# Adding the natural block to the mirrored one: a VectorE add after the transposes, or a ScalarE copy before them

## The edit

ScalarE copies the natural block into the PSUM bank first (`seed_mirror`), and TensorE's transposes accumulate onto it (`start=False`). VectorE's `add_mirror` is gone. ScalarE's order now follows `tensor_order`: at the mirrored chunk c it seeds chunk c + 2. The wait for a free bank moves from TensorE to ScalarE, and the wait for the natural block's load from VectorE to ScalarE. The natural block's ring slot comes free at `seeded`. In the first batch the sigmoids are interleaved with the seeds, and one matmul opens each bank ahead (`open_bank`). The square root of the degrees goes from the end of ScalarE's step to the start of the next, behind the first two seeds.

```diff
+SEED_AHEAD = 2
...
                             if mirror_before:
                                 sp.wait_ge(mirrored, batch_before * NC + KB * unit_before + KB)
+                            elif row_before == col_before:
+                                sp.wait_ge(mirrored, batch_before * NC + KB * unit_before + 2 * h + 2)
                             else:
-                                sp.wait_ge(summed, batch_before * NC + KB * unit_before + 2 * h + 2)
+                                sp.wait_ge(seeded, batch_before * NC + KB * unit_before + 2 * h + 2)
...
-            def add_mirror(b, c):
...
-                dve.wait_ge(mirrored, b * NC + c + 1)
-                if k % 2 == 0:
-                    dve.wait_ge(w_landed[m % W_SLOTS][k // 2], 16 * (b * (NL // W_SLOTS) + m // W_SLOTS + 1))
...
-                    last = dve.tensor_tensor(bank, bank, w_pairs(m, k, first, KB), ALU.add)
-                last.then_inc(summed, 1)
...
-                dve.wait_ge(summed, b * NC + c + 1)
+                dve.wait_ge(mirrored, b * NC + c + 1)
...
+            def seed_mirror(b, c):
+
+                _, I, J, k, col0, width = CHUNKS[c]
+                m = LOAD_OF[I, J]
+                what, n, step_before = ring_before("chunk", c)
+                if what == "y":
+                    if has(b, 2):
+                        act.wait_ge(y_scaled, 2 * (b - 2) + n + 1)
+                elif what == "chunk":
+                    if due(count := (b - step_before) * NC + n + 1):
+                        act.wait_ge(s_ready, count)
+                elif what == "column sums":
+                    if due(count := b):
+                        act.wait_ge(col_copied, count)
+                elif due(count := b):
+                    act.wait_ge(deg_added, count)
+                if isinstance(b, int) and b == 0 and c < MIRROR_BANKS:
+                    act.wait_ge(banks_opened, c + 1)
+                if k % 2 == 0:
+                    act.wait_ge(w_landed[m % W_SLOTS][k // 2], 16 * (b * (NL // W_SLOTS) + m // W_SLOTS + 1))
+                bank, first = mirror[:, mirror_bank(c), 0:width], col0 // P
+                if first % 2 == 1:
+                    last = act.activation(bank[:, 0:P], w_pairs(m, k, first, first + 1), ACT.Copy)
+                    first += 1
+                if first < KB:
+                    last = act.activation(bank[:, P * first - col0:width].rearrange("p (h two q) -> p h two q", two=2, q=P),
+                                          w_pairs(m, k, first, KB), ACT.Copy)
+                last.then_inc(seeded, 1)
...
+                groups = GROUPS if has(b, 0) else END_GROUPS
+                if has(b, 0):
+                    for c in range(SEED_AHEAD if has(b, 1) else EARLY):
+                        seed_mirror(b, c)
+                if has(b, 1):
+                    root_degrees(p)
                 if has(b, 2):
                     copy_y(q, 0, NB)
-                for _, back_products in GROUPS if has(b, 0) else END_GROUPS:
+                for kind, item in tensor_order(has(b, 0), has(b, 1)):
+                    if kind == "mirror" and has(b, 1) and item + SEED_AHEAD < NC:
+                        seed_mirror(b, item + SEED_AHEAD)
+                    if kind == "mirror" and not has(b, 1):
+                        if item >= EARLY:
+                            seed_mirror(b, item)
+                        adjacency_weights(item)
...
             def turn_mirror(b, c):
...
+                pe.wait_ge(seeded, b * NC + c + 1)
                 for j in range(col0 // P, KB):
                     if k == 0 and j % 2 == 0:
                         pe.wait_ge(w_landed[m % W_SLOTS][j // 2], 16 * (b * (NL // W_SLOTS) + m // W_SLOTS + 1))
-                    last = pe.transpose(mirror[:, mirror_bank(c), P * j - col0:P * j - col0 + P],
-                                        w_pairs(m, j, k, k + 1), ident[:, :])
+                    last = pe.matmul(mirror[:, mirror_bank(c), P * j - col0:P * j - col0 + P],
+                                     w_pairs(m, j, k, k + 1), ident[:, :], is_transpose=True,
+                                     start=False, stop=j == KB - 1, skip_group_check=True)
                 last.then_inc(mirrored, 1)
```

More of the change, by code:

```diff
@@ L356, in propagate @@
         mirrored = sem("mirrored")
-        summed = sem("summed")
+        banks_opened = sem("banks_opened")
+        seeded = sem("seeded")
         s_ready = sem("s_ready")
@@ L490, in step @@
                     batch_before = b if m >= W_SLOTS else b - 1
-                    _, _, unit_before, mirror_before = LOADS[before]
+                    row_before, col_before, unit_before, mirror_before = LOADS[before]
                     for h in range(2):
@@ L616, in _ @@
             dve.wait_ge(scale_landed, 16)
-            def add_mirror(b, c):
-                _, I, J, k, col0, width = CHUNKS[c]
-                m = LOAD_OF[I, J]
-                dve.wait_ge(mirrored, b * NC + c + 1)
-                if k % 2 == 0:
-                    dve.wait_ge(w_landed[m % W_SLOTS][k // 2], 16 * (b * (NL // W_SLOTS) + m // W_SLOTS + 1))
[L625 to L632, removed]
-                    last = dve.tensor_tensor(bank, bank, w_pairs(m, k, first, KB), ALU.add)
-                last.then_inc(summed, 1)
             def times_a(b, parity, c):
                 u, I, J, k, col0, width = CHUNKS[c]
-                dve.wait_ge(summed, b * NC + c + 1)
+                dve.wait_ge(mirrored, b * NC + c + 1)
                 if isinstance(b, int) and b == 0:
@@ L748, in step @@
                     scale_x(p, 1 - parity)
-                if has(b, 0):
-                    add_mirror(b, 0)
                 for c in range(NC):
                     if has(b, 0):
-                        if c + 1 < NC:
-                            add_mirror(b, c + 1)
                         times_a(b, parity, c)
@@ L794, in _, with adjacency_weights @@
             act.wait_ge(table_loaded, 1)
-            for c, (_, I, J, k, _, width) in enumerate(CHUNKS):
+            def adjacency_weights(c):
+                _, I, J, k, _, width = CHUNKS[c]
                 act.wait_ge(a_logits, c + 1)
@@ L865, in step @@
                     return
+                groups = GROUPS if has(b, 0) else END_GROUPS
[4 more added lines that the diff above has]
+                    root_degrees(p)
                 if has(b, 2):
                     copy_y(q, 0, NB)
-                for _, back_products in GROUPS if has(b, 0) else END_GROUPS:
+                for kind, item in tensor_order(has(b, 0), has(b, 1)):
[5 more added lines that the diff above has]
+                        adjacency_weights(item)
+                    if kind == "group":
+                        turned_groups = [item + 1]
+                        if item == 0 and not has(b, 0):
+                            turned_groups = [0, 1]
+                    else:
+                        turned_groups = [0] if item == FIRST_TURNS_AT and has(b, 1) else []
+                    back_products = [product for g in turned_groups if g < len(groups) for product in groups[g][1]]
                     for _, _, _, blocks, n in back_products:
@@ L871, in step @@
                             copy_column_sums(b)
-                        if has(b, 1):
-                            copy_back(p, n, blocks)
+                        copy_back(p, n, blocks)
                         if n == COPY_Y_AT and has(b, 2):
@@ L890, in step @@
                                 end_store(p, 0)
-                if has(b, 0):
-                    root_degrees(b)
+                if has(b, 0) and not has(b, 1):
+                    copy_column_sums(b)
             all_steps(act, step)
@@ L909, in turn_u @@
                     last.then_inc(u_turned, 1)
+                for bank in range(2):
+                    open_bank(bank)
             def logits(c):
@@ L922, in logits, with open_bank @@
                           start=False, stop=True).then_inc(a_logits, 1)
+            def open_bank(bank):
+                pe.matmul(mirror[:, bank, :], ident_bf16,
+                          u_left_side.rearrange("p t g r -> p (t g r)")[:, 0:SB], start=True, stop=True)\
+                    .then_inc(banks_opened, 1)
             def turn_mirror(b, c):
@@ L943, in turn_mirror, with turn_into @@
                         pe.wait_ge(w_landed[m % W_SLOTS][j // 2], 16 * (b * (NL // W_SLOTS) + m // W_SLOTS + 1))
-                    last = pe.transpose(mirror[:, mirror_bank(c), P * j - col0:P * j - col0 + P],
-                                        w_pairs(m, j, k, k + 1), ident[:, :])
+                    last = pe.matmul(mirror[:, mirror_bank(c), P * j - col0:P * j - col0 + P],
+                                     w_pairs(m, j, k, k + 1), ident[:, :], is_transpose=True,
+                                     start=False, stop=j == KB - 1, skip_group_check=True)
                 last.then_inc(mirrored, 1)
+            def turn_into(bank, rows):
+                for k in range(KB):
```

(13 more changed lines are left out.)

## What the kernel has to compute

```python
Ws = 0.5 * (W + jnp.swapaxes(W, -1, -2))      # W is (8, 2048, 2048)
A = jax.nn.sigmoid(U @ U.T)                    # U is (2048, 16)
K = Ws * A[None, :, :]
deg = jnp.maximum(K.sum(axis=-1), EPS)
d = jax.lax.rsqrt(deg)
K = K * d[:, :, None] * d[:, None, :]
y = w_scale * jnp.einsum('bnm,bmc->bnc', K, x)
out = layernorm(x + y)
```

## The kernel as it stood

| | |
|---|---|
| time, median of three | 652.63 us |
| lowest of three | 645.53 us |
| span of the profiled execution | 643.2 us |
| TensorE matmul busy | 608.6 us (95%) |
| TensorE weight load busy | 340.1 us (53%) |
| VectorE busy | 420.1 us (65%) |
| ScalarE busy | 188.9 us (29%) |
| GpSimd busy | 330.0 us (51%) |
| HBM traffic over the span | 222 GB/s |
| mean granted TensorE clock | 0.961 |

### Profiler output for the unedited kernel

How to read it: one execution, slowest core, us unless ns; L and a number is a source line. 1 busy time by engine, 2 the same in 40 slices (tenths; PEclk the granted TensorE clock), 3 DMA queues, 4 the chain that set the end, 5 groups by cost and what they waited for, 6 DMA issues and landing times.

```text
span 643.2 us, 11900 instructions
## 1 busy us (share of the span) xinstructions
PE 608.6 (95%) x3558; PEld 340.1 (53%) x3558; DVE 420.1 (65%) x1135; ACT 188.9 (29%) x379; POOL 330.0 (51%) x296
## 2 busy tenths in 40 slices
PE   5799989999999999997999999998999998999994
PEld 4344355655556555654556555655556554655441
DVE  4766577675877487765977487755877486763122
ACT  4423232223222322223222322222222322224432
POOL 0654236462784368551794368651884368552200
PEclk9955699999999999999999999999999999999998
DMA  8879569865898679965898579875798579810100
GB/s 269 259 270 306 171 228 301 306 215 187 260 292 287 195 218 288 303 221 159 259 306 297 179 237 287 290 226 169 253 301 281 186 232 300 266 43 11 34 18 16
DMA packets 87565, 143.54 MB, mean 223 GB/s; under 512 B 5584, under 2 KB 21968, under 8 KB 87504
## 3 DMA queue, kind: packets, MB, share of 16 engines
q1 hardware_dynamic: 78992, 138.56, 67.1%
q10 hardware_dynamic: 8512, 4.20, 2.2%
HBM read 138.54 MB, written 4.19 MB: 222 GB/s over the span
## 4 chain that ended last, share of the span: by engine, by line
PE 86%; DMA 9%; DVE 2%; issue 2%; SPq 1%; ACT 0%; DVEq 0%
PE y L999 28%; PE mirror L944 25%; PE turned L986 16%; PE y L1004 8%; DMA w_ring<-in_adj_dram 8%; PE mirror L978 1%; PE mirror L955 1%; PE y L921 1%; PE y L919 1%; PE turned L921 1%; PE mirror L968 1%; PE turned L919 1%; DVE s_store L652 1%; DMA res<-in_L_gnn_U_dram 1%; SPq L507 1%
## 5 line engine op out<-in xcount | busy, mean ns | idle before, releaser
L583 POOL TENSOR_TENSOR colacc<-colacc,s_store 128x512 f32<-128x512 f32 (+3 forms) x221 | 235.9, 1068 | 117.4 <-DVE s_store L652 105.7
L829 ACT ACTIVATE back<-turned 128x512 f32<-128x512 f32 (+3 forms) x288 | 144.4, 525 | 374.3 <-PE turned L986 373.5
L633 DVE TENSOR_TENSOR mirror<-mirror,w_ring 128x512 f32<-128x512 f32 (+1 forms) x288 | 183.0, 638 | 92.1 <-PE mirror L944 79.5
L944 PEld LDWEIGHTS mirror<-ident,w_ring 128*128 128x128 f32 x1088 | 151.5, 208 | 144.3 <-issue 78.3
L999 PE MATMUL y<-s_store,x_scaled 128*64 128x512 f32 (+3 forms) x640 | 219.1, 553 | 0.0
L944 PE MATMUL mirror<-ident,w_ring 128*128 128x128 f32 x1088 | 197.7, 314 | 17.5 <-DMA w_ring<-in_adj_dram 8.9
L1004 PE MATMUL y<-back,x_scaled 128*64 128x512 f32 (+3 forms) x576 | 199.3, 535 | 0.0
L652 DVE SCALAR_TENSOR_TENSOR s_store<-mirror,a_store 128x512 f32<-128x512 f32 (+1 forms) x320 | 192.2, 602 | 2.5 <-PE y L1004 1.8
L986 PE MATMUL turned<-ident,s_store 128*128 128x128 f32 x960 | 141.2, 275 | 0.2
L986 PEld LDWEIGHTS turned<-ident,s_store 128*128 128x128 f32 x960 | 110.8, 143 | 34.4 <-ACT back L829 18.8
L574 POOL TENSOR_TENSOR colacc<-s_store 128x512 f32<-128x512 f32 (+1 forms) x32 | 36.5, 1142 | 120.5 <-DVE s_store L652 120.5
(11 more groups left out here) (71 smaller groups left out, 208.9 us busy)
## 6 DMA issues: line engine op xcount, KB each, us to landing
w_ring<-in_adj_dram SPq DMA_DIRECT2D x256, 512.0 KB, 6.8
x_in<-in_x_dram SPq DMA_DIRECT2D x8, 512.0 KB, 4.6
out_dram<-res ACTq DMA_DIRECT2D x7, 512.0 KB, 7.9
out_dram<-w_ring ACTq DMA_DIRECT2D x4, 128.0 KB, 1.9
res<-in_L_gnn_U_dram SPq DMA_DIRECT2D x1, 128.0 KB, 3.5
w_col<-in_L_gnn_w_scale_dram ACTq DMA_DIRECT2D x1, 0.5 KB, 2.6
```

The lines of the kernel that those rows point to most:

```text
L583: pool.tensor_tensor(acc, acc, chunk, ALU.add).then_inc(cols_added, 1)
L633: last = dve.tensor_tensor(bank, bank, w_pairs(m, k, first, KB), ALU.add)
L829: act.activation(back[:, n % BACK_SLOTS, 0:P * blocks], turned[:, n % BACK_BANKS, 0:P * blocks], ACT.Copy).then_inc(back_ready, 1)
L944: last = pe.transpose(mirror[:, mirror_bank(c), P * j - col0:P * j - col0 + P], w_pairs(m, j, k, k + 1), ident[:, :])
```

## On the chip

New time over old: 1.0697, so slower.

The kernel got slower: 687.67 us, the median of four runs, against 651.92 us before; the ratio is 1.0697, with a 95% interval from 1.0615 to 1.078. The ratio is taken from the fast runs of each kernel alone and so differs from the quotient of the two medians (1.055). The profiled execution of the changed kernel spans 687.1 us, 43.9 us more than that of before. That is more than the 35.8 us between the medians: the profiled execution of before (643.2 us) lies near its fastest timed run (645.53 us), that of the changed kernel is its slowest (688.95 us).

What follows compares the result with a forecast made beforehand. TensorE was taken to bound the kernel where the change acts (busy 78.67 of 80 us). To 652.6 us the forecast added 11.5, from 14 lost to late loads less 2.5 gained at most: about 664 us, range 646 to 688.

Steps and rivals of the forecast that it cites:

- VectorE's 202 us of adds buy almost nothing: Removing VectorE's adds, off the path, gains at most the 2.5 us PE visibly waited for them ahead of the mirror transposes.
- ScalarE has room for the copies: On ScalarE, roughly 320 copies of 0.60 us, an estimated 170 us beside 188.9 us of work, leave it under 60% busy.
- An accumulating transpose costs what a plain one does: On TensorE, the 1088 transposes stay the same number, and accumulating ones were taken to cost the same as plain ones.
- A late load stops TensorE: With the copy ahead of the transposes, a late natural block's load stops PE, some 2.4 us at the place worked out.
- About one late load in each of seven batches, 1 to 2.4 us each, 14 us in all: Stops of PE by late loads over seven middle batches were to lose 7 to 17 us, taken as 14.
- The one place that the forecast worked out: A late load where VectorE's add began at 244.35: transposes would start at 245.1 instead of 242.70, some 2.4 us later.
- Part of it comes back: After a stop by a late load, PE has work left at a higher DMA lead; no size was given.
- The strongest other way: Copies held behind two-chunk-early seeds stop PE in two places a batch: 685 us, slower by 5%; no separate chance given.

## Looking back

### Why the prediction was right in its direction and wrong in its size

The cause of the slowdown is that the transposes now wait for the natural block's load. The kernel before with nothing but that wait added took 677.16 us against 649.45, which is 27.7 us. With the copies and the accumulating transposes kept but no load to wait for (the identity copied instead), the changed kernel took 655.8 us against 649.24, so about 32 of its 38 us over that baseline were gone. Both figures come from opposite sides and leave 6 to 11 us for the copies, the queue and the rest. The rest (the banks opened ahead, the root of the degrees behind the first copies, ring slots that come free sooner) was not tried alone. The changed kernel that copies the identity keeps the first two, the one that loads the natural block first keeps all three, and they came to within 6.6 and 7.3 us of before.

- VectorE's 202 us of adds buy almost nothing: right. VectorE went from 420.1 to 257.8 us of busy time, and even with the load wait out of the way the kernel took 655.8 or, with the natural block loaded first, 656.5 us, never less than before.
- ScalarE has room for the copies: right. It is busy 50% of the span, and the kernel with every copy in its queue but no wait for a load has a ratio of 0.9994 to 1.0208 to the time before. The estimate of their cost was wrong in its working: 320 copies of 0.60 us are 192 us, not 170; there are 352, and they took 183.0 us (164.7 + 18.3).
- An accumulating transpose costs what a plain one does: right. The median matmul record of these transposes is 283 ns in both traces; their mean rose from 314 to 320 ns, with more of them at the lower clock.
- A late load stops TensorE, because the copy must come before the transposes: right as a mechanism. At one such place the load landed, the copy took 0.62 us, and TensorE began at 108.17 us after 3.12 us of idling. For the signals behind the copy the forecast took 0.15 us; it was 0.05.
- About one late load in each of seven batches, 1 to 2.4 us each, 14 us in all: this is the step that failed, in the size and not in the count. One place a batch did stop TensorE, the first chunk of the unit of blocks (1, 3) and (3, 1), but for 2.7 to 4.5 us: 29.3 us in eight batches, where the kernel before had waited 7.3 us for the mirrored block. With smaller waits elsewhere TensorE's idle time ahead of the transposes grew by 26.6 us. The 1 to 2.4 us were read from VectorE's waits for the load, and VectorE came late to it. What counts after the change is the time from the start of the transposes to the landing. In the trace of before, at the place that later idles 3.12 us:

```profile
99.72 1.22 PE L944 MATMUL mirror<-ident,w_ring 128*128 128x128 f32 x8
...
102.56 0.70 DVE L633 TENSOR_TENSOR mirror<-mirror,w_ring 128x512 f32<-128x512 f32 x1 [0.76 <-DMA w_ring<-in_adj_dram]
```

The last four of these eight transposes are the chunk's; they start at 100.30 us and the load lands at 102.47, 2.17 us later, of which VectorE waited only 0.76. Over the trace of before 15 natural loads landed after their transposes had begun, 35.9 us late in sum, where VectorE shows 11.9 us of waits. The one place that the forecast worked out has the same slip: it counts from 242.70 us, where the third transpose of the chunk starts after a wait, and the first had started at 240.87.
- Part of it comes back: right. In the kernel before, a second place in each of seven batches, the first chunk of the unit of blocks (0, 3) and (3, 0), had its load land 12.2 us late in sum. In the changed kernel, after the longer wait at the first place, it never waits.
- The sum had no term for the clock, and this is the other part of the miss. TensorE was busy 17.6 us longer on the same work, with 41.0 us more at the 1.2 GHz level, in nine stretches that each began during or just after a wait of 2.7 to 4.5 us. In one of them, 108 to 112 us, granted 0.50, two products took 1.12 us each that took 0.64 at full clock. The mean granted clock fell from 0.961 to 0.933. By the Trainium skill ("TensorE: Matmul & The Clock Gate", section "HAM oscillation — how this bites in real kernels"), a wait for DMA between groups of matmuls sends the array back to half clock, so that the next group starts slow; the trace agrees, with TensorE busy 1.05 of 4 us and then granted 0.50 for the next 4. Not all of the 17.6 us is the load's, though: two of the nine waits are at the start of a batch and were there before (3.20 and 2.83 us), without the low clock behind them.
- The strongest other way, two such places a batch and 685 us (14 times 2.4 us on 652.6 would be 686), because copies for the products are held behind those made two chunks early: the time came out there (687.67 us), the reason did not. TensorE's waits ahead of its transposes that do not stand just behind a load grew only from 8.6 to 12.1 us, and with ScalarE copying one chunk ahead in place of two the ratio was 1.0695, against 1.0697. That the time fits is luck.
- The chances gave 0.46 to slower by over 2% and 0.47 to no change. A forecast that names a new wait on the engine that is 98% busy where the change acts should have leaned further to slower.

Idle time ahead of the transposes plus longer busy time, 26.6 + 17.6 us, is 44.2 us and so the whole of the 43.9 us between the two profiled spans. The forecast of 664 us had 11.5 us for both; the medians differ by 35.8.

### What to carry to other kernels

Moving an operand's use from behind the bottleneck engine's work to in front of it moves that operand's load onto the critical path, however cheap the copy is. Before such a change, set the landing of every load beside the start of the work that it will now hold up; how long another engine waited for it says too little (here 11.9 us of waits for loads that were 35.9 us late). Let the order of the loads follow the order of first use: swapping two lines of the load order gave back 31 us in the changed kernel and cost 30 us in the old one. Count new waits of TensorE twice, as idle time and as the slow clock that can follow: here TensorE was idle 26.6 us longer there and busy 17.6 us longer.

### What the runs showed of the hardware

- ScalarE's copy of 128x512 f32 into PSUM, from pairs interleaved in SBUF, takes 640 ns on average (224 of them in the changed kernel); VectorE's copy of the same takes 692 ns in the kernel where it makes them, so it is no faster here.
- An f32 transpose that accumulates onto what ScalarE wrote in the bank has the same median record, 283 ns, as a plain one. The Trainium skill ("TensorE: Matmul & The Clock Gate", section "Part 4: PE-mode transpose") names about 275 ns for a bf16 transpose within a kernel; the transposes out of `s_store` in both traces, f32, have a median of 273 ns.
- One short stall can bring the low clock: after the 3.12 us wait before 108.17 us, the clock was granted at 0.50 in 108 to 112 us, and four transposes took 1.13 us in place of 0.74. It need not: in the kernel before, waits of 3.20 and 2.83 us left it at 1.00.
- A transpose can start 0.09 us after the load that it waited for lands (the kernel before with the added wait). With ScalarE's copy between them it is 0.76 us.
- A wait that comes to stand among several waits of one instruction may be named after another: the kernel with TensorE's added wait for the load idles 32.7 us before its transposes, of which the profile names 19.3 "issue", 13.2 VectorE's product and nothing the load, though 22.7 us of it end 0.09 us after the natural load's landing.
